# An AdaLN transformer block: the next input turned by VectorE blocks and a DRAM pass instead of by TensorE

**Profile.** The page is one execution under the profiler, slowest core; times in us unless marked ns, Lnnn a source line. Parts: engine busy times, 40 slices in busy tenths (PEclk is TensorE's granted clock), DMA queues, the critical chain, the costliest instruction groups (busy, mean ns, idle before and its releaser), DMA issues. The chain is left out here.

```text
span 1594.7 us, 27504 instructions
## 1 busy us (share of the span) xinstructions
PE 1529.7 (96%) x9432; PEld 1371.6 (86%) x9432; DVE 1056.4 (66%) x2866; ACT 900.6 (56%) x1907; POOL 1030.8 (65%) x1007
## 2 busy tenths in 40 slices
PE   7899999999999999999999999999999958999998
PEld 5788998899889988988899889988988847888887
DVE  5677677767776777677767766776677554566643
ACT  4665656556665666556555666565656543454442
POOL 3887777677767767786777677767776623343432
PEclk9999999999999999999999999999999978999999
DMA  6554555444544454454445444544454431222221
GB/s 249 160 157 144 180 160 161 133 133 146 176 133 140 147 167 133 146 162 136 142 150 163 141 133 146 159 133 153 145 162 134 143 109 61 83 95 92 80 97 49
DMA packets 172573, 220.58 MB, mean 138 GB/s; under 512 B 12346, under 2 KB 168034, under 8 KB 172178
## 3 DMA queue, kind: packets, MB, share of 16 engines
q1 hardware_dynamic: 172434, 218.84, 43.5%
HBM read 126.42 MB, written 92.37 MB: 137 GB/s over the span
## 5 line engine op out<-in xcount | busy, mean ns | idle before, releaser
L326 POOL TENSOR_SCALAR probs<-probs,inv_sum 128x512 f32<-128x512 f32 (+3 forms) x512 | 264.9, 538 | 299.9 <-DVE inv_sum L554 299.9
L403 ACT ACTIVATE probs<-probs,neg_max 128x512 f32<-128x512 f32 (+3 forms) x512 | 281.9, 552 | 252.9 <-DVE neg_max L547 252.8
L313 POOL TENSOR_TENSOR pt_lo<-pt_lo,pt_hi 128x1280 fp32r<-128x1280 f32 x128 | 378.6, 2958 | 15.0 <-ACT pt_hi L378 14.3
L523 DVE STREAM_TRANSPOSE blocks<-probs 128x384 f32<-128x384 f32 (+2 forms) x640 | 236.5, 415 | 3.7 <-POOL probs L326 3.0
L378 ACT ACTIVATE pt_hi<-pt_lo 128x1280 fp32r<-128x1280 f32 x128 | 162.9, 1273 | 125.0 <-DMA pt_lo<-p_dram 124.8
L547 DVE CUSTOM_DVE_ANT_0 probs<-psum,mask 128x512 f32<-128x512 f32 (+3 forms) x512 | 221.8, 484 | 9.4 <-PE psum L600 7.9
L600 PE MATMUL psum<-ht_hi,ws_hi 128*128 128x512 f32 x512 | 202.4, 395 | 0.0
L600 PE MATMUL psum<-ht_lo,ws_hi 128*128 128x512 f32 x512 | 202.0, 394 | 0.0
L600 PE MATMUL psum<-ht_hi,ws_lo 128*128 128x512 f32 x512 | 201.8, 394 | 0.0
L600 PE MATMUL psum<-kt_hi,qt_hi 128*128 128x512 f32 (+3 forms) x512 | 172.5, 337 | 23.4 <-DVE v_lo L573 17.4
L307 POOL TENSOR_TENSOR ws_lo<-wqk,ws_hi 128x512 fp32r<-128x512 f32 x128 | 165.3, 1292 | 19.5 <-POOL ws_hi L305 3.5
(11 more groups left out here) (169 smaller groups left out, 3964.6 us busy)
## 6 DMA issues: line engine op xcount, KB each, us to landing
p_dram<-blocks SPq DMA_DIRECT2D x128, 640.0 KB, 3.1
pt_lo<-p_dram SPq DMA_DIRECT2D x512, 160.0 KB, 3.0
f_wb<-w_dram SPq DMA_DIRECT2D x16, 768.0 KB, 5.3
xin<-in_x SPq DMA_DIRECT2D x8, 512.0 KB, 4.7
xres<-in_x SPq DMA_DIRECT2D x8, 512.0 KB, 5.1
x_dram<-y SPq DMA_DIRECT2D x8, 512.0 KB, 4.2
xin<-x_dram SPq DMA_DIRECT2D x8, 512.0 KB, 4.3
xres<-x_dram SPq DMA_DIRECT2D x8, 512.0 KB, 4.7
```

Of the source, the lines that this page charges most:

```text
L313: pool.tensor_tensor(flat[1], flat[1].bitcast(F32), flat[0], ALU.subtract).then_inc(pt_split, 1)
L326: pool.tensor_scalar(row, row, inv_sum[:, t:t + 1], 1.0, ALU.mult, ALU.mult).then_inc(p_norm, 1)
L403: act.activation(row, row, ACT.Exp, bias=neg_max[:, t:t + 1], scale=-1.0, accum_out=row_sum[:, t:t + 1]).then_inc(p_exp, 1)
L523: dve.transpose(blocks[:, :, first:first + 3 * (count - 1) + 1:3, :].rearrange("p c j q -> p j c q"), probs[:, at:at + count * P].rearrang ...
```

**Old kernel.**

- time, median of 3: 1594.96 us (1592.88 to 1596.07)
- profiled execution: its time / its span: 1596.74 / 1594.7 us
- PE, PEld (weight loads) busy: 1529.7, 1371.6 us (96%, 86%)
- DVE (VectorE) busy: 1056.4 us (66%)
- ACT (ScalarE) busy: 900.6 us (56%)
- POOL (GpSimd) busy: 1030.8 us (65%)
- granted clock of TensorE, mean: 0.989
- from one batch's first transpose to the next one's (427.3 to 582.1 us): 154.80 us, PE busy 153.02
- DRAM traffic from 120 to 1280 us: 148 GB/s

**Computes.**

```python
# x: 8 batches x 512 tokens x 256; 16 heads of 128
h = layernorm(x) * (1 + ca) + sa
q, k, v = (einsum('bsd,hed->bhse', h, W) for W in (W_Q, W_K, W_V))
scores = where(causal, -1e9, einsum('bhse,bhme->bhsm', q, k) * scale)
z = einsum('bhsm,bhme->bhse', softmax(scores), v)
x = x + ga * einsum('bhse,hde->bsd', z, W_O)
h = layernorm(x) * (1 + cb) + sb
x = x + gb * ffn(h)            # routed experts and a shared one
```

**Modification.** The eight TensorE transposes per batch go. VectorE turns the centred input in 32x32 blocks into `y` (heads 7 and 8), the result is stored to a new DRAM tensor `t_dram` (head 9), read back into `xin` by four transfers (head 10), and scaled by ScalarE from there (head 11). The rounding is at head 12, ahead of that of the turned probabilities, and the rests at heads 13 and 14. Statistics (heads 3 and 4), centring (5 and 6), turning and rests stand between the masks and the reciprocal of their head; before, statistics, centring and rests stood at the end of theirs. The first batch is still turned by TensorE.

```diff
-    XIN_AT, MEASURE_AT, CENTER_AT, TURN_AT, SPLIT_AT = 1, 4, 6, 8, 10
+    XIN_AT, TURN_AT, MODULATE_AT, SPLIT_AT = 1, 9, 11, 13
+    MEASURE_TILES = {3: (0, 1, 2), 4: (3,)}
+    MEASURED_AT = 4
+    TURN_TILES = {7: (0, 1), 8: (2, 3)}
+    CENTER_TILES = {5: (0, 1), 6: (2, 3)}
+    REST_CHUNK = {SPLIT_AT: 0, SPLIT_AT + 1: 1}
...
                 if h == XIN_AT:
-                    sp.wait_ge(ln_psum, b * DC + DC)
+                    sp.wait_ge(ht32_ready, b * DC + DC)
...
+                if h == TURN_AT:
+                    sp.wait_ge(x_turned, b * NT + NT)
+                    sp.dma_start(t_dram, y[:].rearrange("p t d -> p (t d)")).then_inc(x_turned_stored, DMA_INC)
+                if h == TURN_AT + 1:
+                    sp.wait_ge(x_turned_stored, b * DMA_INC + DMA_INC)
+                    quads = t_dram.rearrange("(q i) (c g n) -> g i c q n", i=Q, c=DC, g=QUADS)
+                    for g in range(QUADS):
+                        sp.dma_start(xin[g * Q:(g + 1) * Q].rearrange("p t d -> p (t d)")
+                                     .rearrange("p (c q n) -> p c q n", c=DC, q=QUADS), quads[g])\
+                          .then_inc(x_turned_loaded, DMA_INC)
...
+            def ht_modulate(b, shift, at):
+
+                act.wait_ge(x_turned_loaded, b * (QUADS * DMA_INC))
+                turned = xin[:].rearrange("p t d -> p (t d)").rearrange("p (c q t j) -> p c t q j", c=DC, q=QUADS, t=NT)
+                for c in range(DC):
+                    act.activation(ht32[:, c, :].rearrange("p (t q j) -> p t q j", t=NT, q=QUADS), turned[:, c],
+                                   ACT.Identity, bias=mod_t[:, shift + c, at], scale=mod_t[:, shift + DC + c, at])\
+                       .then_inc(ht32_ready, 1)
...
+                if h == MODULATE_AT:
+                    if last:
+                        act.wait_ge(mod_ready, 2)
+                        ht_modulate(b + 1, 2 * DC, slice(0, 1))
+                    else:
+                        ht_modulate(b + 1, 0, slice(b + 1, b + 2))
+                if h == SPLIT_AT - 1:
+                    ht_round(b + 1, 1 - n)
                 if h >= 1:
                     round_turned(i - 1, b, h - 1)
...
-                if h == SPLIT_AT:
-                    ht_round(b + 1, 1 - n)
...
-                if h == TURN_AT:
...
-                        ht_evacuate(b + 1, V_BANK, 0, slice(b + 1, b + 2))
...
+            def turn_input(b, t):
+
+                alone(dve, x_centred, b * NT + t + 1)
+                turned = y[:].rearrange("p t d -> p (t d)").rearrange("p (r t j) -> p r t j", t=NT, j=Q)
+                dve.transpose(turned[:, :, t, :], xin[:, t, :].rearrange("p (r j) -> p r j", j=Q)).then_inc(x_turned, 1)
...
             def gate_output(b, done):
...
+                dve.wait_ge(x_turned_stored, b * DMA_INC + DMA_INC)
...
+                if h in MEASURE_TILES:
+                    layer_norm_statistics(b + 1, MEASURE_TILES[h])
+                if h in CENTER_TILES:
+                    layer_norm_apply(b + 1, CENTER_TILES[h])
+                if h in TURN_TILES:
+                    dve.wait_ge(y_free, b * DMA_INC + DMA_INC)
+                    for t in TURN_TILES[h]:
+                        turn_input(b + 1, t)
+                if h in REST_CHUNK:
+                    ht_rest(b + 1, 1 - n, REST_CHUNK[h])
                 dve.wait_ge(p_exp, i * NT + NT)
                 dve.reciprocal(inv_sum[:], row_sum[:]).then_inc(sum_inv, 1)
...
-                if h == MEASURE_AT:
-                    layer_norm_statistics(b + 1)
-                if h == CENTER_AT:
-                    layer_norm_apply(b + 1)
-                if h == SPLIT_AT:
-                    for c in range(DC):
-                        ht_rest(b + 1, 1 - n, c)
...
-                        if h == TURN_AT + 1:
-                            pe.wait_ge(ht32_ready, b * DC + DC + (1 if t == 2 else 2))
...
-                if h == TURN_AT:
-                    pe.wait_ge(s_masked, i * NT + NT)
-                    layer_norm_transposes(b + 1, V_BANK)
```

More of the change, by code:

```diff
@@ L70, in rows, with attention_layer @@
     return dram[b].rearrange("(t p) d -> p t d", p=P)
-def attention_layer(nc, shared, x, wqk_d, wv_d, wo_d, c_d, wmod_d, up_d, small, x1, p_dram):
+def attention_layer(nc, shared, x, wqk_d, wv_d, wo_d, c_d, wmod_d, up_d, small, x1, p_dram, t_dram):
     psum, stage, mod_t, gates, ident, xin, ht32, hts, xres, y, up_loaded, small_loaded, y_free = shared
@@ L164, in attention_layer @@
         ln_ready = sem("ln_ready")
+        x_centred = sem("x_centred")
+        x_turned = sem("x_turned")
+        x_turned_stored = sem("x_turned_stored")
+        x_turned_loaded = sem("x_turned_loaded")
         ln_psum = sem("ln_psum")
@@ L336, in step @@
                     pool.tensor_tensor(y[:], y[:], xres[:], ALU.add).then_inc(x1_ready, 1)
-                if h == MEASURE_AT:
+                if h == MEASURED_AT:
                     layer_norm_rstd(b + 1)
@@ L448, in _, with layer_norm_statistics, layer_norm_apply @@
         def _(dve):
-            def layer_norm_statistics(b):
+            def layer_norm_statistics(b, tiles=range(NT)):
                 dve.wait_ge(x_loaded, b * DMA_INC + DMA_INC)
-                for t in range(NT):
+                for t in tiles:
                     dve.bn_stats(stats[:, t, :], xin[:, t, :]).then_inc(ln_chain, 1)
[L454 to L460, removed]
+                if NT - 1 in tiles:
+                    alone(dve, ln_chain, b * 2 * NT + NT)
+                    for t in range(NT):
+                        dve.bn_aggr(mv[:, t, :], stats[:, t, :]).then_inc(ln_chain, 1)
+                    dve.wait_ge(ln_chain, b * 2 * NT + 2 * NT)
+                    dve.tensor_scalar(mv[:, :, 1], mv[:, :, 1], LN_EPS, None, ALU.add).then_inc(ln_var, 1)
+            def layer_norm_apply(b, tiles=range(NT)):
                 dve.wait_ge(ln_rstd, b + 1)
-                for t in range(NT):
+                for t in tiles:
                     last = dve.tensor_scalar(xin[:, t, :], xin[:, t, :], mv[:, t, 0:1], rstd[:, t:t + 1],
                                              ALU.subtract, ALU.mult)
-                last.then_inc(ln_ready, 1)
+                    last.then_inc(x_centred, 1)
+            def turn_input(b, t):
+                alone(dve, x_centred, b * NT + t + 1)
+                turned = y[:].rearrange("p t d -> p (t d)").rearrange("p (r t j) -> p r t j", t=NT, j=Q)
+                dve.transpose(turned[:, :, t, :], xin[:, t, :].rearrange("p (r j) -> p r j", j=Q)).then_inc(x_turned, 1)
             def ht_rest(b, n, c):
@@ L493, in shift_and_scale @@
                 return dve.tensor_scalar(mod_t[:, at + DC:at + 2 * DC, :], src[:, DC:, :], 1.0, None, ALU.add)
+            dve.wait_ge(x_centred, NT)
+            dve.sem_inc(ln_ready, 1)
             dve.wait_ge(mod_psum, 1)
@@ L715, in step @@
                         queries_keys(i + 1, 1 - n)
-                elif True:
+                else:
                     queries_keys(i + 1, n)
@@ L1377, in adaln_block @@
     p_dram = nc.dram_tensor("p_dram", [2, QUADS, P, (SEQ // P) * (SEQ // P + 1) // 2 * Q], F32).ap()
+    t_dram = nc.dram_tensor("t_dram", [P, (SEQ // P) * D], F32).ap()
     NT = SEQ // P
@@ L1409, in adaln_block @@
                  (b_raw[:], bstack_d))
-        attention_layer(nc, shared, x, wqk_d, wv_d, wo_d, c_d, wmod_d, up_d, loads, x1, p_dram)
+        attention_layer(nc, shared, x, wqk_d, wv_d, wo_d, c_d, wmod_d, up_d, loads, x1, p_dram, t_dram)
         feed_forward_layer(nc, shared, (wg, bg, b_gate, b_up, b_sup, b_raw), x1, down_d, out)
```

**Outcome.** Run time went up by 0.91%.

The changed kernel takes 1611.34 us (median of 5, 1606.01 to 1614.18) against 1594.96 us before. The medians differ by 16 us; the ratio is 1.0091, with a 95% interval of 1.0073 to 1.0108, so the change makes the kernel slower.

The account below looks back on a forecast made before the run. TensorE was taken to set the pace of the attention stage: 1594.96 - 6.3 (transposes) - 14 (waits for v_lo) + 1.5 (added ScalarE work and traffic) = about 1576 us, range 1569 to 1590.

Parts of the forecast that it names:

- The transposes' 6.3 us: Eight transposes per batch leave TensorE's stream: 0.79 us between starts, 6.3 us saved for eight batches.
- The 14 us of waits: TensorE's 17.4 us of waits for v_lo, after VectorE's extra blocks at step ends: some 14 us to go.
- the allowance of 1 to 2 us for ScalarE and the transfers: ScalarE's scalings and rounding ahead of the turned probabilities' rounding, plus about 1 MB queue traffic per batch: 1 to 2 us.
- The strongest way to slower: VectorE pieces overrun their gap, or scaling and transfers come late: 0.3 us in 64 heads, near 1608 us; slower 0.06.

**Why the prediction was wrong.**

The forecast was 1576 us (1569 to 1590), by four terms: 1594.96, less 6.3 for the transposes that leave TensorE, less 14 for waits that VectorE's pieces had caused, plus 1 to 2 for what is added on ScalarE and the transfer queue. It came out at 1611.34 us.

**The main cause.** ScalarE's scaling of the turned input was programmed for head 11, but the loads that bring this input from DRAM are issued in SyncE's step 10, behind the loads of head 10's probabilities, when ScalarE is already at the end of head 11's exponentials. ScalarE stood some 4.7 us in each batch (38.6 us in all), with v_hi, the rounded values, behind it in its program. VectorE's v_lo, the rest of the values, came late, and TensorE idled 2.9 to 3.8 us in head 12 of each batch (25.8 us in all). With the scaling moved from head 11 to head 12 and nothing else, the kernel took 1571.85 us; with the loads issued 4.5 us sooner and the scaling left, 1578.14 us. So the late load costs 33 to 39.5 us, more than everything that the change gains (22 us, the kernel with the scaling at head 12 against the kernel before, 1593.88 us beside it).

**The cost behind the gap.** A quarter to a third of that is TensorE's clock, which stood at 0.50 (1.2 GHz) for about 3.4 us behind six of the eight gaps in the profiled execution, at 1.44 to 1.59 us each. With the gaps filled by repeated products, and everything else as late as before, the kernel took 1599.0 instead of 1611.34 us: 12.3 us. The gaps' own 25.8 us and these 12.3 make 38.1, against the 39.5 measured for the whole (the 25.8 are from one profiled execution, the other two numbers are differences of medians).

**The transposes' 6.3 us: right in size.** They were priced by the distance between starts, 0.79 us for eight, not by the sum of their durations, 2.2 us. The kernel with the VectorE pieces moved and TensorE still turning took 1577.66 us, the one with the scaling at head 12 1571.85: 5.8 us. This is no clean measurement of the transposes, since the two also differ by the transfer through DRAM and by the heads of scaling, rounding and rests. The Trainium skill ("Trainium Kernel Development and Optimization", section "Performance Expectations") says that busy time of matmuls, being pipelined, is a bad metric for how close a kernel is to roofline; here the trace agrees in that the durations would have promised 17 us.

**The 14 us of waits: nearly borne out.** With VectorE's statistics, centring and rests placed between masks and reciprocal, and nothing else changed, the wait for v_lo fell from 17.4 to 6.1 us; with the whole change and the scaling at head 12 it fell to 4.3. That is 11.3 and 13.1 us of the 14. The pieces alone brought 16.2 us of time, but part of this is luck for the forecast: 5 us are not waits for v_lo, and in the profiled executions the mean granted clock was 0.992 instead of 0.989, with no difference in the steady part that the forecast looked at.

**The step that failed: the allowance of 1 to 2 us for ScalarE and the transfers.** It compared 1.45 us of scaling with a 1.54 us wait that ScalarE had anyway, and counted the added traffic, and both were right in size (the scaling took 1.52 us): no wait of TensorE follows from the same work once it is in head 12. It took the data as there, and did not ask when they arrive. The numbers were at hand in the trace of the kernel before, where these are SyncE's loads of head 8 and, in ScalarE's step for head 9, the last instruction ahead of the place of the scaling:

```profile
275.17 1.73 SPq L249 DMA_DIRECT2D pt_lo<-p_dram  x4
...
278.28 0.60 ACT L373 ACTIVATE kt_hi<-psum 128x512 fp32r<-128x512 f32 x1 [0.39 <-PE psum L600]
```

The loads of the probabilities took 3.0 us (median) from issue to landing. An estimate from these rows: four more loads queued behind them would be issued by 278.6 us and land at 281.6 us, while ScalarE is ready to read at 278.9 us, a wait of nearly 3 us in each batch. It was 4.7 us. The strongest way to slower had been named as strided scaling and transfers that "come late", but as some 0.3 us in each of 64 heads, to 1608 us. That this lies near the measured time is luck: it was one gap of about 3 us in each of 8 batches, and the clock behind it had no place in the sum.

**What does not close.** In the profiled execution the growth of the wait for v_lo (12.2 us), six falls of the clock (9.3 us) and the transposes (-6.3 us) make 15.2 us, while the spans differ by 10.0. Of the rest, 1.8 us is a shorter wait for the gates in the first batch (2.9 to 1.1 us) and 1.2 us a wait for the centred input, ahead of the first transposes, that the trace after does not have; some 2 us were not assigned. Nor were the 6 us between the two kernels that undo the late load. Why the clock fell after one gap of 3.1 us and not after another was not tried either; that the executions of the changed kernel scatter over 8 us, with clocks of 0.978 to 0.985, fits a varying number of falls, but only one trace was counted.

**What to carry to other kernels.**

Where engines work on different heads at the same time, a head's number in one program is no time: before moving work to a step, put the start of its transfer, the landing and the start of its reader side by side on the trace's clock, and leave a whole step between issue and use where the reader has critical work behind it in program order. A wait on an engine that is idle half the time is not free if what stands behind it releases the limiting engine; and a gap on TensorE is to be priced with the clock behind it. When a change has several parts, one run of each part alone shows quickly that a loss of 16 us can hide a gain of 22.

**What the runs showed of the hardware.**

A single idle gap of about 3.1 us, in a stream at a granted clock of 1.00 (2.4 GHz) for 150 us before it, was followed by about 3.4 us at 0.50 (1.2 GHz), at a price of 1.44 us; the falls behind five more gaps, of 3.1 to 3.8 us, cost 1.57 to 1.59 us each, and two, of 3.1 and 2.9 us, nothing. A shorter gap can have it too, as in the kernel with the scaling at head 12 (TensorE's timeline, then the table by stretch):

```profile
204.67 0.51 PE L641 MATMUL psum<-kt_hi,qt_hi 128*128 128x384 f32 x1 [2.32 <-DVE v_lo L621]
```

```profile
206.00:207.00 1.00, 1.00 (x6) 1.00 (x6) 0.50 (x3) 0.67 (x2) 0.00 (x0) 0.50 0.91 187
```

At the same place of the batch a gap of 1.84 us in the changed kernel had no fall behind it, nor had the 16 gaps of up to 1.2 us in the kernel before between 120 and 1240 us.

VectorE's pieces became shorter by being moved. These are the groups of centring and rests over the whole span, in the kernel before and in the kernel after (line, engine, operation, tiles, shapes, count | busy us, mean ns | idle before):

```profile
L464 DVE TENSOR_SCALAR xin<-xin,mv,rstd 128x256 f32<-128x256 f32 x36 | 30.8, 914 | 1.2 <-POOL rstd L298 1.2
L471 DVE TENSOR_TENSOR ht_lo<-ht,ht_hi 128x512 fp32r<-128x512 f32 x17 | 29.1, 1748 | 3.9 <-ACT ht_hi L367 3.9
```

```profile
L493 DVE TENSOR_SCALAR xin<-xin,mv,rstd 128x256 f32<-128x256 f32 x36 | 16.9, 515 | 12.5 <-POOL rstd L317 12.5
L506 DVE TENSOR_TENSOR ht_lo<-ht,ht_hi 128x512 fp32r<-128x512 f32 x17 | 13.2, 776 | 3.6 <-ACT ht_hi L395 3.6
```

The means fall from 914 to 515 ns and from 1748 to 776 ns for the same shapes. At the end of a step they ran beside GpSimd's subtraction of 2.96 us (253.27 to 256.23 us, with the centring from 254.25 us on, its first tile 2.1 us long against 0.4 us for the others), and a rest that began at 293.75 us took 3.08 us beside a subtraction from 293.31 to 296.27 us, the next one 0.68 us; between masks and reciprocal GpSimd mostly waits for that reciprocal. The Trainium skill ("Perfetto Trace Analysis", section "Optimizing Scalar/DVE Operations") says that the two engines share an SBUF read port; the overlap in the trace agrees with it, though no run here took GpSimd's work away alone, so the cause is argued and not shown.
